# Both mixture routers with the gate weights stationary, logits turned by transposes, and the one-hot work interleaved with the first silu products

### What is the reference?

```python
# first mixture (called C): 16 experts, top 4
h = _rms(x, ff_ln_w)
logits = h @ wg                                    # (.., 256) @ (256, 16)
topv, topi = jax.lax.top_k(logits, TOP_K)
gate = jax.nn.softmax(topv, -1)
weights = jnp.zeros_like(logits).at[bidx, sidx, topi].set(gate)
a = jax.nn.silu(jnp.einsum('bsd,edh->bseh', h, w1)) * jnp.einsum('bsd,edh->bseh', h, w3)
y = jnp.einsum('bseh,ehd->bsed', a, w2)
moe = jnp.einsum('bsed,bse->bsd', y, weights)
...
# second mixture (called E): 32 experts, top 8
logits = x @ gate_weight.T                         # (1024, 256) @ (256, 32)
probs = jax.nn.softmax(logits.astype(jnp.float32), axis=-1)
topv, topi = jax.lax.top_k(probs, TOP_K)
...
combine = combine.at[jnp.arange(T)[:, None], topi].add(routing_weights)
acc = acc + h @ w_d.T * c_e[:, None]               # for each expert
```

### Which lines change?

In both routers the gate weights become the stationary operand (32 columns in C, 64 in E, where rounded part and rest go together, or half of them), and 512 tokens of hT are streamed per product, in two chunks with a PSUM bank each. The result has experts on partitions. ScalarE copies it to a new SBUF tile, by_expert, and eight transposes on TensorE put the logits into the bank and the layout that VectorE read before. In mixture C, the rounding of the gate weights is moved between the two halves of the last norm, the copy of the indices to ahead of the softmax sum, and the sixteen small one-hot operations and the reduction, once a helper behind the first two silu products, are spread: four comparisons before the first product, four between the two, and the eight multiplications and the reduction behind the second.

```diff
-def router_logits(pe, bank, i, hT, w):
+def router_logits(pe, bank, c, hT, w):
     experts = w.shape[-1]
-    both = bank[:, i * 2 * experts:(i + 1) * 2 * experts]
-    of_tile = slice(i * P, (i + 1) * P)
-    pe.matmul(both, hT[:, 0, 0, of_tile], w[:, :, 0, :], start=True, stop=False)
+    both, first = bank[0:2 * experts, :], bank[0:experts, :]
+    of_chunk = slice(c * BANK, (c + 1) * BANK)
+    pe.matmul(both, w[:, 0, :, :].rearrange("p r e -> p (r e)"), hT[:, 0, 0, of_chunk], start=True, stop=False)
     for k in range(KD):
-        pe.matmul(both[:, 0:experts], hT[:, 1, k, of_tile], w[:, 0, k, :], start=False, stop=False)
+        pe.matmul(first, w[:, k, 0, :], hT[:, 1, k, of_chunk], start=False, stop=False)
     for k in range(1, KD):
-        mm = pe.matmul(both, hT[:, 0, k, of_tile], w[:, :, k, :], start=False, stop=k == KD - 1)
+        mm = pe.matmul(both, w[:, k, :, :].rearrange("p r e -> p (r e)"), hT[:, 0, k, of_chunk], start=False, stop=k == KD - 1)
     return mm
+
+def turned_logits(pe, bank, c, by_expert, ident):
+    wide = by_expert.shape[0]
+    for i in range(c * BANK // P, (c + 1) * BANK // P):
+        tr = pe.transpose(bank[:, i * wide:(i + 1) * wide], by_expert[:, i * P:(i + 1) * P], ident[0:wide, 0:wide])
+    return tr
...
@@ mixture_top4, tensor
-                for i in range(TILES):
-                    if i % 2 == 0:
-                        pe.wait_ge(s_hT_rest, KD * (i // 2 + 1))
-                    mm = router_logits(pe, ps[:, 4, :], i, hT, wg)
+                for c in range(CPE):
+                    pe.wait_ge(s_hT_rest, KD * TILES // 2 // CPE * (c + 1))
+                    router_logits(pe, ps[:, 5 + c, :], c, hT, wg).then_inc(s_experts_ps, 1)
+                for c in range(CPE):
+                    pe.wait_ge(s_experts, c + 1)
+                    mm = turned_logits(pe, ps[:, 4, :], c, by_expert, ident)
                 mm.then_inc(s_logits_ps, 1)
@@ scalar, behind the rounding of hT
+                for c in range(CPE):
+                    act.wait_ge(s_experts_ps, c + 1)
+                    act.activation(by_expert[:, c * CHUNK:(c + 1) * CHUNK], ps[0:2 * C_EXPERTS, 5 + c, :], ACT.Copy).then_inc(s_experts, 1)
@@ vector
-                vector_rmsnorm(dve, rms, lambda i: h[:, last + i, :], lambda i: h[:, last + i, :], BATCH - 1)
+                rmsnorm_square(dve, rms, lambda i: h[:, last + i, :], BATCH - 1)
                 dve.wait_ge(m.s_c_gate, 16)
-                dve.tensor_copy(wg[:, 0], m.c_wg[:, :, :]).then_inc(s_wg, 1)
+                dve.tensor_copy(wg[:, :, 0], m.c_wg[:, :, :]).then_inc(s_wg, 1)
                 dve.wait_ge(s_wg, 1)
...
+                rmsnorm_result(dve, rms, lambda i: h[:, last + i, :], lambda i: h[:, last + i, :], BATCH - 1)
...
+                dve.wait_ge(s_top, 2 * TILES)
+                dve.tensor_copy(named[:, :, :], idx[:, :, 0:C_TOP]).then_inc(s_hot, 1)
                 dve.wait_ge(s_z, 2)
...
-                products(0, 0)
-                dve.wait_ge(s_top, 2 * TILES)
-
-                vector_one_hot_sum(dve, t, m, "c", idx[:, :, 0:C_TOP], ez, (s_gates, 3), C_EXPERTS, C_TOP, gate[:, :, :], s_acc)
+                dve.wait_ge(s_hot, 1)
+                for i in range(TILES // 2):
+                    hot(i)
+                product(0, 0, 0)
+                for i in range(TILES // 2, TILES):
+                    hot(i)
+                product(0, 0, 1)
+                dve.wait_ge(s_gates, 3)
+                for i in range(TILES):
+                    dve.wait_ge(s_hot, 2 + i)
+                    dve.tensor_tensor(same[:, i], same[:, i], ez[:, i].unsqueeze(1).to_broadcast(slots), ALU.mult).then_inc(s_hot, 1)
+                dve.wait_ge(s_hot, 1 + 2 * TILES)
+                dve.tensor_reduce(gate[:, :, :], same[:, :, :, :], AX.X, ALU.add).then_inc(s_acc, 8)
                 dve.wait_ge(s_acc, 8)
...
@@ mixture_top8, tensor
-                for i in range(TILES):
-                    if i % 2 == 0:
-                        pe.wait_ge(s_hT_rest, i // 2 + 1)
-                    mm = router_logits(pe, ps[:, 4, :], i, hT, gateT)
+                for c in range(CHUNKS):
+                    pe.wait_ge(s_hT_rest, TILES // 2 // CHUNKS * (c + 1))
+                    router_logits(pe, ps[:, 5 + c, :], c, hT, gateT).then_inc(s_experts_ps, 1)
+                for c in range(CHUNKS):
+                    pe.wait_ge(s_experts, c + 1)
+                    mm = turned_logits(pe, ps[:, 4, :], c, by_expert, ident)
                 mm.then_inc(s_logits_ps, 1)
@@ scalar
                 split_block(0)
+                for c in range(CHUNKS):
+                    act.wait_ge(s_experts_ps, c + 1)
+                    act.activation(by_expert[:, c * CHUNK:(c + 1) * CHUNK], ps[0:2 * E_EXPERTS, 5 + c, :], ACT.Copy).then_inc(s_experts, 1)
                 split_block(1)
```

More of the change, by code:

```diff
@@ L1286, in mixture_top4 @@
         hT = t.sb("c_hT", [P, 2, KD, TOK], F32R)
-        wg = t.sb("c_wg_parts", [P, 2, KD, C_EXPERTS], F32R)
+        wg = t.sb("c_wg_parts", [P, KD, 2, C_EXPERTS], F32R)
+        by_expert = t.sb("c_by_expert", [2 * C_EXPERTS, TOK])
         w = t.sb("c_w_parts", [P, BODY, 2, 3, KD, DIM], F32R)
@@ L1294, in mixture_top4 @@
         gate = t.sb("c_gate", [P, TILES, C_EXPERTS])
+        named, same = t.sb("c_named", [P, TILES, C_TOP]), t.sb("c_same", [P, TILES, C_EXPERTS, C_TOP])
         sil = t.sb("c_sil", [P, 2, KH, CHUNK])
@@ L1297, in mixture_top4 @@
         act_in = t.sb("c_act", [P, 2, 2, KH, CHUNK], F32R)
-        (s_hT_ps, s_hT, s_hT_rest, s_wg, s_logits_ps, s_logits, s_top, s_z, s_gates, s_w, s_w_rest, s_up, s_sil, s_hid,
+        (s_hT_ps, s_hT, s_hT_rest, s_wg, s_experts_ps, s_experts, s_logits_ps, s_logits, s_top, s_hot, s_z, s_gates, s_w, s_w_rest, s_up, s_sil, s_hid,
          s_act, s_act_rest, s_down, s_acc) = (
             t.sem("c_" + s) for s in (
-                "hT_ps", "hT", "hT_rest", "wg", "logits_ps", "logits", "top", "z", "gates", "w", "w_rest", "up", "sil", "hid",
+                "hT_ps", "hT", "hT_rest", "wg", "experts_ps", "experts", "logits_ps", "logits", "top", "hot", "z", "gates", "w", "w_rest", "up", "sil", "hid",
                 "act", "act_rest", "down", "acc"))
@@ L1412, in _ @@
                 last = TILES - TPB
-                vector_rmsnorm(dve, rms, lambda i: h[:, last + i, :], lambda i: h[:, last + i, :], BATCH - 1)
+                rmsnorm_square(dve, rms, lambda i: h[:, last + i, :], BATCH - 1)
                 dve.wait_ge(m.s_c_gate, 16)
-                dve.tensor_copy(wg[:, 0], m.c_wg[:, :, :]).then_inc(s_wg, 1)
+                dve.tensor_copy(wg[:, :, 0], m.c_wg[:, :, :]).then_inc(s_wg, 1)
                 dve.wait_ge(s_wg, 1)
-                dve.tensor_tensor(wg[:, 1], m.c_wg[:, :, :], wg[:, 0].bitcast(F32), ALU.subtract).then_inc(s_wg, 1)
+                dve.tensor_tensor(wg[:, :, 1], m.c_wg[:, :, :], wg[:, :, 0].bitcast(F32), ALU.subtract).then_inc(s_wg, 1)
+                rmsnorm_result(dve, rms, lambda i: h[:, last + i, :], lambda i: h[:, last + i, :], BATCH - 1)
                 dve.wait_ge(m.s_b_weights, 96)
@@ L1431, in _, with product, hot @@
                 dve.tensor_tensor(logits[:, :, :], parts[:, :, 0, :], logits[:, :, :], ALU.add).then_inc(s_logits, 1)
+                def product(turn, n, a):
+                    dve.wait_ge(s_sil, (turn * STEPS + n) * KH + a + 1)
+                    dve.tensor_tensor(hidden[:, n % 2, a, :], sil[:, n % 2, a, :], ps[:, 2 * a + 1, :], ALU.mult).then_inc(s_hid, 1)
                 def products(turn, n):
                     for a in range(KH):
-                        dve.wait_ge(s_sil, (turn * STEPS + n) * KH + a + 1)
-                        dve.tensor_tensor(hidden[:, n % 2, a, :], sil[:, n % 2, a, :], ps[:, 2 * a + 1, :], ALU.mult).then_inc(s_hid, 1)
+                        product(turn, n, a)
+                slots = [P, C_EXPERTS, C_TOP]
+                def hot(i):
+                    dve.tensor_tensor(same[:, i], named[:, i].unsqueeze(1).to_broadcast(slots),
+                                      const(m, "expert")[:, 0:C_EXPERTS].unsqueeze(2).to_broadcast(slots), ALU.is_equal).then_inc(s_hot, 1)
                 dve.wait_ge(s_hT_rest, KD * TILES // 2)
@@ L1897, in mixture_top8 @@
         hT = t.sb("e_hT", [P, 2, KD, TOK], F32R)
-        gateT = t.sb("e_gateT", [P, 2, KD, E_EXPERTS], F32R)
+        gateT = t.sb("e_gateT", [P, KD, 2, E_EXPERTS], F32R)
+        by_expert = t.sb("e_by_expert", [2 * E_EXPERTS, TOK])
         logits = t.sb("e_logits", [P, TILES, E_EXPERTS])
@@ L1915, in mixture_top8 @@
         sums = t.sb("e_sums", [P, CHUNKS, KD, CHUNK])
-        (s_hT_ps, s_hT, s_hT_rest, s_gateT, s_logits_ps, s_r, s_z, s_top, s_hot, s_weight, s_wT_ps, s_wT, s_w, s_w_rest, s_up,
+        (s_hT_ps, s_hT, s_hT_rest, s_gateT, s_experts_ps, s_experts, s_logits_ps, s_r, s_z, s_top, s_hot, s_weight, s_wT_ps, s_wT, s_w, s_w_rest, s_up,
          s_sil, s_hid, s_gated, s_act, s_act_rest, s_down, s_sums, s_sums_odd, s_turned, s_x) = (
```

(6 more changed lines are left out.)

### Where does the old version spend its time?

One profiled execution on the slowest core, in us unless ns is written; L12 is line 12 of the kernel. 1 busy time (PEld: TensorE's weight loads), 2 busy tenths in 40 slices (PEclk: granted clock), 3 DMA queues, 4 the chain that ended last, 5 costly groups with the idle time before them and its releaser, 6 DMA issues. The chain is left out here.

```text
span 1323.6 us, 22637 instructions
## 1 busy us (share of the span) xinstructions
PE 1229.8 (93%) x7864; PEld 995.9 (75%) x7864; DVE 732.5 (55%) x2184; ACT 667.2 (50%) x1668; POOL 533.0 (40%) x505
## 2 busy tenths in 40 slices
PE   5799987999999999789999999889999988999998
PEld 4676654667776776678888888679998977788885
DVE  5477644757758666453333333756666655633337
ACT  3676653656566566334444443466555643333333
POOL 3311005545544454235555554133322322455546
PEclk9999997999999999889999999999999998999999
DMA  7011101000000000411111110000000002333422
GB/s 245 21 37 31 32 12 49 1 1 1 1 1 1 1 1 1 146 61 48 48 48 48 48 48 1 22 0 1 1 1 1 1 1 84 112 112 111 123 69 96
DMA packets 43328, 55.27 MB, mean 42 GB/s; under 512 B 6592, under 2 KB 36032, under 8 KB 42976
## 3 DMA queue, kind: packets, MB, share of 16 engines
q1 hardware_dynamic: 43232, 54.03, 13.5%
HBM read 48.64 MB, written 1.18 MB: 38 GB/s over the span
## 5 line engine op out<-in xcount | busy, mean ns | idle before, releaser
L106 PE MATMUL ps<-c_hT,c_w_parts 128*128 128x512 f32 x768 | 181.2, 392 | 0.6 <-DVEq L1439 0.6
L106 PEld LDWEIGHTS ps<-c_hT,c_w_parts 128*128 128x128 f32 x768 | 143.1, 189 | 29.1 <-issue 0.7
L106 PE MATMUL ps<-e_hT,e_up 128*128 128x512 f32 x576 | 139.8, 395 | 0.1
L1495 POOL TENSOR_TENSOR c_act<-c_hidden,c_act 128x512 fp32r<-128x512 f32 x64 | 81.6, 1296 | 131.4 <-ACT c_act L1395 131.4
L1862 POOL TENSOR_TENSOR d_prob<-d_prob,d_inv 128x512 f32<-128x512 f32 x64 | 66.6, 1042 | 157.8 <-DVE d_inv L1817 157.6
L106 PEld LDWEIGHTS ps<-e_hT,e_up 128*128 128x128 f32 x576 | 109.1, 190 | 24.8 <-DVE e_hidden L2105 0.5
L1229 POOL TENSOR_TENSOR b_prob<-b_prob,b_inv 128x256 f32<-128x256 f32 (+1 forms) x128 | 103.6, 830 | 43.7 <-DVE b_inv L1094 43.6
L1177 ACT ACTIVATE b_prob<-b_prob,b_nmax 128x128 f32<-128x128 f32 (+1 forms) x256 | 113.4, 447 | 8.2 <-DVE b_nmax L1105 8.0
L1735 ACT ACTIVATE d_prob<-d_prob,d_nmax 128x256 f32<-128x256 f32 x128 | 64.4, 504 | 86.4 <-DVE d_nmax L1812 86.4
L1392 ACT ACTIVATE c_sil<-ps 128x512 f32<-128x512 f32 x64 | 38.4, 599 | 135.4 <-PE ps L106 135.4
L1435 DVE TENSOR_TENSOR c_hidden<-c_sil,ps 128x512 f32<-128x512 f32 x64 | 44.0, 688 | 110.9 <-ACT c_sil L1392 110.7
(11 more groups left out here) (327 smaller groups left out, 2826.2 us busy)
## 6 DMA issues: line engine op xcount, KB each, us to landing
c_w<-in_L_ffn_w SPq DMA_DIRECT2D x48, 256.0 KB, 3.1
e_raw<-in_e_blocks SPq DMA_DIRECT2D x24, 384.0 KB, 3.2
e_spread<-e_weights SPq DMA_DIRECT2D x16, 384.0 KB, 4.4
a_kz<-a_kT SPq DMA_DIRECT2D x128, 32.0 KB, 1.8
e_spread<-e_weights SPq DMA_DIRECT2D x16, 256.0 KB, 4.3
wq<-in_L_ffn_wq SPq DMA_DIRECT2D x1, 2048.0 KB, 11.5
wo<-in_L_ffn_wo SPq DMA_DIRECT2D x1, 2048.0 KB, 16.8
wq<-in_L_xattn_Wq SPq DMA_DIRECT2D x1, 2048.0 KB, 11.0
```

The costliest lines, as they stand in the source:

```text
L106: mm = pe.matmul(out, lhsT[a], rhs[b], start=start and n == 0, stop=stop and n == len(terms) - 1)
L1495: pool.tensor_tensor(act_in[:, n % 2, 1, a, :], hidden[:, n % 2, a, :], act_in[:, n % 2, 0, a, :].bitcast(F32), ALU.subtract).then_inc(s_a ...
```

### How long did it take before?

| what | value |
| --- | --- |
| median of three runs | 1326.86 us (1326.84 to 1327.23) |
| profiled execution, its own time | 1325.39 us |
| span of the profiled execution | 1323.6 us |
| mean granted clock of TensorE | 0.974 |
| busy, PE (TensorE matmul) | 1229.8 us, 93% |
| busy, PEld (TensorE weight load) | 995.9 us, 75% |
| busy, DVE (VectorE) | 732.5 us, 55% |
| busy, ACT (ScalarE) | 667.2 us, 50% |
| busy, POOL (GpSimd) | 533.0 us, 40% |

### What was expected?

TensorE was taken to bound both stretches, through the router and, in mixture C, a wait for gates. 2.6 + 1.3 + 3 + 1.5, about 8.4 us, gave 1318.5 us, between 1314.0 and 1322.5 us.

### What happened to the run time?

The edit hardly moved the run time (-0.35%).

The changed kernel takes 1322.51 us (median of ten runs, 1319.48 to 1324.67); beside it the kernel before took 1327.39 us (median of ten, 1325.97 to 1328.44). The ratio is 0.9965, 95% interval 0.9957 to 0.9973: 4.9 us faster by the medians.

The account below looks back on a forecast made before the run.

Parts of the forecast that it names:

- Routers: Both routers: eight streamed products replace 32 in each, so experts start about 2.6 us earlier in C, 1.3 us in E.
- the other side: Both routers: streaming with 32 stationary columns takes two passes, 7.5 us per router, ending near 1330 us; slower given chance 0.04.
- some 2 us: Router: with eight streamed products, one exposed copy and the transposes, its chain ends some 2 us earlier.
- One-hot work: Mixture C, TensorE's 4.61 us wait for the gates: comparisons moved to where GpSimd is idle or silu waits save 3 us.
- multiplications that run freely: Mixture C, multiplications left beside GpSimd's work: if they run freely, all 4.61 us of TensorE's wait vanish.
- ones that alternate with GpSimd: Mixture C, multiplications left beside GpSimd's work: if they take turns with it, only about 1.3 us vanish.
- Clock: Mixture C: the clock falls in the wait for the gates and slows the next 24 products; 1.5 us won back.

### Why was the prediction right in direction and wrong in size?

The prediction put the time at 1318.5 us, about 8.4 us below the kernel before; it came 4.9 us below. The main cause of these 4.9 us is that both routers end earlier: with the one-hot work alone put back to its old place, the kernel was still 3.7 us below the kernel before. The steps that failed are the one-hot work and the clock, 4.5 us of the 8.4: most of what the spread of the one-hot work could give did not come. Point by point:

- **Routers, forecast 2.6 us in C and 1.3 us in E: held in C, and in E in this pair of traces.** The first expert product came 2.70 us and 1.28 us earlier in its stage. Eight streamed products at the lower clock were put at 3.6 us and took 3.60 us, so the doubled cost that the prediction named as the other side, 7.5 us per router, did not come; copy and transposes were put at 1.5 us and took 1.41 us. In C, 1.40 of the 2.70 us come from rounding the gate weights inside the norm: with both routers put back and that rounding kept, the first expert product came 1.40 us earlier. In the kernel before, that cast of 32 columns stood behind the norm and took 1.24 us beside GpSimd; inside the norm it took 0.17 us. The router itself gave 1.3 us in C: from its first product to the logits it took 5.01 us in place of 7.09, but its first product now waits for the rests of four tiles of hT in place of two, and started 1.79 us behind the first rest in place of 1.02. The prediction does not name this wait and gives no working for the step from "some 2 us" to 2.6 and 1.3, so the close agreement is in part luck. In E it depends on the clock too: in one trace with the old router and the clock still at its upper level, the first expert product came 8.65 us into the stage, earlier than the 9.86 us of the changed kernel.
- **One-hot work, forecast 3 us of the 4.61 us pause: mis-sized, 1.25 us.** The prediction named both ways, multiplications that run freely (4.61 us) and ones that alternate with GpSimd (about 1.3 us), and took a value between. They alternated: the eight took 6.70 us with a median of 1302 ns, and TensorE still waited 3.39 us for the gates. In the kernel before they had taken 1.16 us, as the copy of the indices and the comparisons had met GpSimd's five instructions in their place. With the routers as changed and the one-hot work put back alone, the first down product came 1.25 us later in its stage. With one of the two inputs moved to PSUM and nothing else, a multiplication took 215 ns, the pause went, and the kernel took 1315.89 us. With all one-hot work ahead of the first product, where GpSimd is idle, it took 1317.08 us. A value between two modes, either of which excludes the other, was the wrong way to put it.
- **Clock, forecast 1.5 us back: wrong.** That term hung on the pause going away. The pause stayed, the clock fell in it, and the 24 down products took 5.49 us in place of 4.51, so 0.98 us was lost. Where the pause went, they took 2.99 us. With both routers put back the clock held through a pause of 3.38 us, and they took 3.01 us; why it fell in the changed kernel's 3.39 us is open.
- **A term that was missing.** The sum took expert products that start earlier as time won in full. In C the clock returned about 18.5 us into the stage whether these products had started 12.7, 14.0 or 15.4 us into it, and the 48 first products took 13.84, 13.35 and 12.84 us. Of the 2.70 us, 1.00 us was given back so.

At the first down product of C this closes: 2.70 us from router and rounding, less the 1.00 us, and 1.23 us from the spread make 2.93 us, from 32.84 to 29.91 us behind the stage's first transposes. Behind it the changed kernel's trace gives 0.98 us back in the down products, and 0.57 us over the rest of E. That leaves 2.0 us in C and 0.7 us in E, 2.7 us of the measured 4.9. The other 2.2 us are not assigned. How long the clock stays low varies by as much: with the changed router, mixture E took 225.2 us in this trace and 222.6 to 222.7 us in three others, and with the old one 225.9 and 224.3 us.

The Trainium skill, on the page SBUF — State Buffer, section "SBUF: two separate sides", says that VectorE and GpSimd share a pair of SBUF ports which one instruction holds to its end, and that a VectorE instruction with two SBUF inputs needs it when GpSimd reads SBUF. The trace agrees: 1302 ns with two inputs from SBUF, 215 ns with one of them in PSUM, GpSimd busy in both.

The Trainium skill, on the page TensorE: Matmul & The Clock Gate, section Part 1, says that how many products a kernel runs at the low clock differs from run to run. The traces agree: with the same code in E, the clock was back 8 us into the stage in three of them and 14 us in another.

### What carries over to other kernels?

When small VectorE work is moved, look at what GpSimd does at the new place: instructions of 0.2 us with two SBUF inputs cost 1.3 us each beside GpSimd's of 1.3 us, and moving one input to PSUM, or the work to where GpSimd is idle, was worth about another 6 us here. Where a forecast has two modes, price each and choose by the rows, rather than take the mean. TensorE work that starts earlier while the clock is low is not won in full: count it at the low clock until the place where the rows show the clock to return.

### What did the runs show of the hardware that was not expected?

Who waits for whom is not fixed. In mixture C, VectorE got one multiplication through per GpSimd instruction. In mixture E of the same trace, five multiplications with two inputs from SBUF, 128x256 in place of 128x64, ran in a row and it was GpSimd that waited (timeline of the changed kernel):

```profile
1129.99 2.95 POOL L2231 TENSOR_TENSOR e_up<-e_raw,e_up 128x512 fp32r<-128x512 f32 x1 [3.04 <-ACT e_down L2057]
1130.03 1.75 DVE L2187 TENSOR_TENSOR e_same<-e_same,e_top 128x256 f32<-128x256 f32 x5
```

Elsewhere in E that GpSimd instruction took 1.29 us. What decides between the two cases was not tried. Two inputs are not the only case: a cast of 32 columns, with one input from SBUF, took 1.24 us (gate weights) and 1.30 us (indices) beside GpSimd, and 0.17 and 0.18 us where GpSimd was idle.

Nor was it tried why the clock of C returned at one place of the stage in all six traces, 18.5 to 18.8 us in, while in E it did not. The weight transfer of that stage ends within 0.8 us of it each time (the DMA share falls from over 0.9 to under 0.5), and whether that has a part in it is open.
